# Cross-attention with a quantised FFN on one core: the order of the first batch's last projections, and the place where the FFN weights are made

## The chip, the cores and the metric

One Trainium2 chip, one of its cores, one launch. The metric is the device time of the launch in microseconds (us). Three runs of the kernel before took 498.59, 498.65 and 500.09 us, median 498.65.

## What is computed

x has 8 batches of 512 tokens with 256 features, the context 8 batches of 1024 keys. Cut to what matters, the reference is:

```
q = layernorm(x) @ w_q;  k = ctx @ w_k;  v = ctx @ w_v        # 16 heads of 64
scores = where(mask, -inf, q k^T / 8)
x = x + softmax(scores) v @ w_o
w = simulate_quantize_int4(kernel)         # a grid of max|kernel| / 7
h = layernorm(x)
x = x + h @ w + bias + (h @ a) @ b
```

The mask leaves the same short window of keys to every query, so the kernel works on 160 gathered keys a batch: 128 of its own, and 32 that lie with those of three other batches in one tile.

## The kernel before, in words

Every fp32 matrix is kept as two fp16 halves, a high and a low one, and a product is three matmuls. A projection, a transpose or a tail product is called an **item**. TensorE (PE) writes an item into one of three PSUM banks, ScalarE (ACT) copies the high half out, VectorE (DVE) subtracts it from the bank and writes the low half, and with that the bank is free for the item three later: `claim` waits for it. The items are `h` and `c` (the gathered keys turned over: shared rest, own keys), `x0`, `x1` (tokens turned over), `q0` to `q7`, `k0` to `k3`, `v0`, `v1` (values of the own keys), `r0`, `r1` (values of the rest); and in the tail of a tile of 128 queries `o0`, `o1`, `w`, `n`, `f`, of which `f` multiplies with the FFN weights.

The attention of a batch is cut into 16 **slots** (4 tiles of queries by 4 groups of 4 heads). In slot k PE makes the scores of slot k+2 (`scores`, L997) and the weighted values of slot k-3 (`weighted_values`, L929 and L1018), then the slot's items: projections of the next batch and tail items of a finished tile, by tables. Scores live in two buffers. The loop of a slot is: DVE takes the maxima (`maxima`, L812 and L816), ACT the exponentials (`exps`, L682), GpSimd (POOL) splits the probabilities into halves (`split_probs`, L589 to L595), a DMA on SyncE's queue (SP) turns them (L512), PE weighs the values, DVE divides (`normalise`, L878 and L879). Scores of slot k+2 wait for the exponentials of slot k, a third split for the DMA of the first, and weighted values k for normalise k-1.

Ahead of slot 0 stands a start with items in the order of the table `ALL_PROJ`, with scores, maxima and exponentials of slots 0 to 3 put behind some of them by name, and the layernorm of the second batch (`norm_apply`, L689, four tiles on ACT). Slots 0 and 1 then turn over the second batch's keys and tokens (`c`, `x0`, `x1`), slots 2 to 4 make its k.

The FFN weights are made on DVE: `ffn_grid` (L473 to L475) and `ffn_weights` (L483 to L486, which adds the product of the two low-rank matrices, `lora`), ACT makes their high half (L733) and DVE the low one (L901); the first item that needs them is `f` of the first tile in slot 14. Each engine runs its own instructions in order: what waits holds all behind it.

```
if s.k == 1:
    ffn_grid(dve)
if s.k == 3:
    ffn_weights(dve)
if s.k == 5:
    dve.wait_ge(split_hi, 5)
```

Of the kernel before, what the change touches and what calls it, by code (L numbers as in the profile page):

```python
# [37 lines left out]
def xattn_ffn(nc, x, ctx_in, mask, w_q, w_k, w_v, w_o, kern, bias, lora_a, lora_b, out):  # L38
# [21 lines left out]
    with es:  # L60
# [127 lines left out]
        attn = [f.take([HD]) for _ in range(2)]  # L188
        lora_at = Layout()
        lora_at.at = f.at  # L190
        lora = lora_at.take([DT, D])
        oT_hi = f.take([HT, P], fp16)
# [19 lines left out]
        t_rstd = f.take([1])  # L212
        t_shift = f.take([1])


# [131 lines left out]
        def item_evacuation(eng, kind, i, j, src, copy, scale_copy):  # L347
# [6 lines left out]
            if kind == "k":  # L354
# [23 lines left out]
        QUAD_ITEMS = {5: "h", 7: "r0", 11: "r1"}  # L378
        FIRST_PROJ = [["c", "x0"], ["x1"], ["k0", "k1"], ["k2"],
                      ["k3", "q0"], ["q1"], ["q2"], ["q3", "q4"],  # L380
# [8 lines left out]
        AHEAD = ["x0", "x1"] + [f"q{i}" for i in range(6)]  # L389
        ALL_PROJ = AHEAD + ["h", "c", "q6", "k0", "q7", "k1", "k2", "k3", "v0", "v1", "r0", "r1"]  # L390
        SPLIT = ("o0", "o1", "n")
# [176 lines left out]
        def fast_pool(pool):  # L568
# [34 lines left out]
            def slot(s):  # L603
# [11 lines left out]
                if s.u == 1 and s.norm_ahead:  # L615
                    pool.wait_ge(item_made, ALL_PROJ.index("c") + 1 if s.batch == 0 else items_at[s.k - 1 - NS] + 1)
                    gather(s.batch + 2)
# [17 lines left out]
        def fast_act(act):  # L635

            def item(s, i, name):
# [5 lines left out]
                if kind == "c":  # L643
                    own = slice(REST * ((s.batch + 1) % GROUP), REST * ((s.batch + 1) % GROUP + 1))
                    ins = nc.scalar.activation(cT_hi[:, :, 0:P], bank[:, 0:D].rearrange("p (d k) -> p d k", d=DT),
                                               ACT.Copy)
                    act.wait_ge(item_done, rest_ready(s.batch + 1))
                    nc.scalar.activation(cT_hi[:, :, P:WINDOW], rT_hi[:, :, own], ACT.Copy)
# [54 lines left out]
            for i, name in enumerate(ALL_PROJ):  # L703
                if i < len(AHEAD):
                    continue
                item(s, i, name)
                if name == "k0":
                    act.wait_ge(rows_made, 2)
                    for par in range(2):
                        nc.scalar.activation(v_hi[par][:, :, DH], ones_h[:, 0:H], ACT.Copy, scale=span[:, KEEP:KEEP + 1])  # L710
                    nc.scalar.activation(vs_hi[:, :, DH], ones_h[:, 0:H], ACT.Copy,
                                         scale=span[:, REST_KEEP:REST_KEEP + 1]).then_inc(keep_made, 1)
                if name == "k1":
                    exps(0)
                if name == "k3":
                    exps(1)
                if name in ("v1", "r1"):
                    half = int(name == "r1")
                    for t in range(ST // 2 * half, ST // 2 * (half + 1)):
                        norm_apply(t, 2)  # L720
                    exps(2 + half)

            def slot(s):
# [5 lines left out]
                if DEEP - 1 <= s.k < LAST - 1:  # L729
                    exps(s.k + 1)  # L730
                if s.k == 4:
                    act.wait_ge(ffn_made, 1)
                    nc.scalar.activation(f_ffn_hi, ffn_w[:, :, :], ACT.Copy).then_inc(split_hi, 1)  # L733
# [11 lines left out]
        def fast_dve(dve):  # L745
# [72 lines left out]
            for i, name in enumerate(ALL_PROJ):  # L818
                if i < len(AHEAD) - 2:
                    continue  # L820
                item(start, i, name)
                if name == "k1":
                    maxima(0)
                if name == "k2":
                    maxima(1)
                if name == "v0":
                    maxima(2)
                if name == "r0":
                    maxima(3)
                if name == "c":  # L830
                    for t in range(ST):
                        norm_stats(t, 32)
                if name == "k0":
                    norm_var()
# [50 lines left out]
            def slot(s):  # L885
# [7 lines left out]
                if DEEP - 1 <= s.k < LAST - 1:  # L893
                    maxima(s.k + 1)
                if s.k == 1:
                    ffn_grid(dve)
                if s.k == 3:
                    ffn_weights(dve)
                if s.k == 5:
                    dve.wait_ge(split_hi, 5)  # L900
                    nc.vector.tensor_tensor(f_ffn_lo, ffn_w[:, :, :], f_ffn_hi, ALU.subtract).then_inc(ffn_split, 1)  # L901
# [17 lines left out]
        def fast_pe(pe):  # L919
# [18 lines left out]
            def item(s, i, name):  # L938
# [3 lines left out]
                if kind == "c":  # L942
                    b = s.batch + 1
                    pe.wait_ge(gathered[b % 2], 16 * (b // 2 + 1))
# [77 lines left out]
            for i, name in enumerate(ALL_PROJ):  # L1022
                if i < len(AHEAD):
                    continue
                if name in ("k0", "v0"):
                    pe.wait_ge(split_lo[{"k0": 1, "v0": 2}[name]], 1)
                if name == "k0":
                    pe.wait_ge(item_done, ALL_PROJ.index("c") + 1)
                item(start, i, name)
                if name == "k1":  # L1030
                    scores(0)
                if name == "k2":
                    scores(1)
                if name == "v0":
                    scores(2)
                if name == "r0":
                    scores(3)
            pe.wait_ge(keep_made, 1)
# [612 lines left out]
```

## Time and profile before

| what | value |
|---|---|
| median of three runs | 498.65 us |
| the profiled execution's own time | 499.79 us |
| its span, first to last instruction | 496.5 us |
| granted TensorE clock, mean | 0.977 |
| PE busy | 449.6 us (91%) |
| DVE busy | 403.6 us (81%) |
| POOL busy | 398.5 us (80%) |
| ACT busy | 328.1 us (66%) |

The profiled execution is 1.14 us above the median, and 3.29 us of it lie outside its span. A share of busy time is a mean over stages, so the rows below are read by stretches. In a timeline the number in brackets is the idle time of the engine before the row, and what ended it.

### The profile page before, as it was taken

The page shows a single profiled execution, that of the slowest core. Times are in us where ns is not written, and L with a number is a line of the kernel's source. Part 1 is how long each engine was busy: PE and PEld are TensorE (multiplying, and loading weights), DVE is VectorE, ACT ScalarE, POOL GpSimd, SP SyncE. Part 2 cuts the span into 40 slices and gives each one's busy share as a digit, 9 for nine tenths or more (in the row PEclk, how much of TensorE's full clock was granted, in tenths as well). Part 3 has the DMA queues.
Part 4 walks back from the last instruction along what each step waited for, and adds up shares of the span by engine and source line. Part 5 has one row for each costly group of instructions (what it writes and reads, how often), then busy time and mean ns, then how long its engine had stood idle before and what let it go on. Part 6 is the DMA issues. An engine that isn't in the chain of part 4 may idle for free.

```text
span 496.5 us, 15468 instructions
## 1 busy us (share of the span) xinstructions
PE 449.6 (91%) x5855; PEld 326.8 (66%) x5855; DVE 403.6 (81%) x1110; ACT 328.1 (66%) x845; POOL 398.5 (80%) x659
## 2 busy tenths in 40 slices
PE   3777989999999999999999999999999999888884
PEld 1344756786766866777766866687667876566672
DVE  5886689987988989787988989888988888777762
ACT  5977566866577766776677766776677666655621
POOL 5787478999888978788788988798787977889941
PEclk9899799999999999999999999999999999999897
DMA  8602776697957996689758975899777976769971
GB/s 292 207 23 43 141 171 119 127 204 152 172 118 144 197 142 118 125 185 157 147 120 138 196 155 117 150 172 167 139 132 125 164 153 123 146 113 180 165 122 37
DMA packets 218817, 71.91 MB, mean 145 GB/s; under 512 B 202785, under 2 KB 216882, under 8 KB 218738
## 3 DMA queue, kind: packets, MB, share of 16 engines
q1 hardware_dynamic: 217680, 69.25, 73.0%
q0 software_dynamic: 480, 1.31, 0.9%
q8 instruction: 49, 0.80, 0.6%
q10 hardware_dynamic: 578, 0.30, 0.2%
q14 instruction: 30, 0.25, 0.2%
HBM read 14.71 MB, written 4.19 MB: 38 GB/s over the span
## 4 chain that ended last, share of the span: by engine, by line
PE 43%; DVE 26%; ACT 17%; POOL 8%; issue 4%; DMA 1%; DVEq 0%; POOLq 0%; ACTq 0%
PE ps_b L929 32%; ACT arena L682 8%; DVE ps_a L812 7%; PE ps_a L997 6%; DVE arena L805 4%; DVE arena L794 2%; ACT arena L661 2%; DVE arena L879 2%; POOL arena L589 2%; PE ps_b L1055 2%; POOL arena L593 2%; PE ps_b L1018 2%; ACT arena L633 1%; ACT arena L673 1%; DVE arena L816 1%
## 5 line engine op out<-in xcount | busy, mean ns | idle before, releaser
L929 PE MATMUL ps_b<-arena 128*128 128x65 f16 (+3 forms) x3324 | 320.8, 249 | 7.7 <-DVE arena L879 3.4
L929 PEld LDWEIGHTS ps_b<-arena 128*128 128x128 f16 x3324 | 222.0, 99 | 83.1 <-issue 6.4
L682 ACT ACTIVATE arena<-ps_a,arena 128x160 f32<-128x160 f32 x512 | 160.4, 397 | 92.6 <-DVE arena L816 84.1
L593 POOL TENSOR_TENSOR arena<-arena 128x512 f16<-128x512 f32 x128 | 147.9, 1155 | 0.0
L589 POOL CAST arena<-arena 128x512 f16<-128x512 f32 x128 | 78.0, 610 | 54.7 <-ACT arena L682 52.8
L812 DVE TENSOR_REDUCE ps_a<-ps_a 128x4 f32<-128x640 f32 x128 | 105.3, 823 | 0.0
L997 PE MATMUL ps_a<-arena 64*128 64x160 f16 x1536 | 76.5, 233 | 13.2 <-ACT arena L682 13.1
L997 PEld LDWEIGHTS ps_a<-arena 64*128 64x128 f16 x1536 | 50.9, 95 | 38.2 <-issue 20.9
L1018 PE MATMUL ps_b<-arena 128*128 128x65 f16 x512 | 72.1, 194 | 0.0
L879 DVE TENSOR_TENSOR arena<-ps_b,arena 128x256 f32<-128x256 f32 x128 | 54.3, 424 | 4.4
L805 DVE TENSOR_TENSOR arena<-ps_b,arena 128x512 f16<-128x512 f32 x60 | 41.1, 686 | 19.2 <-ACT arena L673 17.8
L699 ACT ACTIVATE arena<-ps_b 128x512 f16<-128x512 f32 x64 | 38.6, 603 | 26.4 <-PE ps_b L1055 26.4
L595 POOL TENSOR_TENSOR arena<-arena 128x128 f16<-128x128 f32 x128 | 54.5, 426 | 0.0
L590 POOL CAST arena<-arena 128x256 f16<-128x256 f32 x128 | 51.1, 399 | 0.0
L1018 PEld LDWEIGHTS ps_b<-arena 128*128 128x128 f16 x512 | 50.4, 99 | 0.0
L846 DVE TENSOR_TENSOR arena<-ps_b,arena 128x512 f16<-128x512 f32 x64 | 43.9, 686 | 5.7 <-DVE mask_u L871 1.0
L673 ACT ACTIVATE arena<-ps_b 128x512 f16<-128x512 f32 x58 | 35.0, 604 | 16.6 <-PE ps_b L929 15.5
L1055 PE MATMUL ps_b<-ident,arena 128*128 128x128 f32 x256 | 38.6, 274 | 0.6 <-DVE arena L879 0.5
L1055 PEld LDWEIGHTS ps_b<-ident,arena 128*128 128x128 f32 x256 | 30.2, 141 | 5.6 <-issue 0.8
L611 POOL TENSOR_TENSOR arena<-arena,neg_half 128x1 f32<-128x1 f32 x32 | 17.7, 552 | 17.4 <-DVE arena L867 17.1
L878 DVE RECIPROCAL arena<-ps_b 128x4 f32<-128x4 f32 x128 | 22.2, 174 | 3.0 <-PE ps_b L1018 2.7
L816 DVE TENSOR_SCALAR arena<-ps_a 128x4 f32<-128x4 f32 x128 | 20.7, 162 | 4.4
(142 smaller groups left out, 423.0 us busy)
## 6 DMA issues: line engine op xcount, KB each, us to landing
arena<-in_x_dram SPq DMA_DIRECT2D x8, 512.0 KB
mask_u<-in_x_dram SPq DMA_DIRECT2D x32, 128.0 KB, 2.9
out_dram<-mask_u SPq DMA_DIRECT2D x32, 128.0 KB, 2.7
arena<-arena SPq DMA_TRANSPOSE x128, 4.0
arena<-arena SPq DMA_DIRECT2D x24, 65.0 KB, 2.7
arena<-in_L_xattn_w_q_dram SPq DMA_DIRECT2D x1, 1024.0 KB, 8.4
arena<-in_L_xattn_w_k_dram SPq DMA_DIRECT2D x1, 1024.0 KB, 10.4
arena<-in_L_xattn_w_v_dram SPq DMA_DIRECT2D x1, 1024.0 KB, 12.0
```

The lines of the kernel that those rows point to most:

```text
L589: nc.gpsimd.tensor_copy(hi_main, main).then_inc(p_hi_made, 1)
L590: nc.gpsimd.tensor_copy(rests[:, :, 0:2, :], rest.unsqueeze(2).broadcast_to([P, GROUP, 2, REST])) \
L593: nc.gpsimd.tensor_tensor(lo_main, main, hi_main, ALU.subtract)
L595: nc.gpsimd.tensor_tensor(rests[:, :, 2, :], rest, rests[:, :, 0, :], ALU.subtract).then_inc(p_lo_made, 1)
L682: ins = nc.scalar.activation(probs[k % 2][:, h, :], p_scores[k % 2][:, h % 2, h // 2 * WINDOW:(h // 2 + 1) * WINDOW], ACT.Exp, bias=neg_ma ...
L805: ins = nc.vector.tensor_tensor(f_q[par][:, 1, j, :], bank[:, :], f_q[par][:, 0, j, :], ALU.subtract)
L812: link(nc.vector.tensor_reduce(p_max[k % 2].rearrange("p (i e) -> p e i", e=2), p_scores[k % 2][:, :, 0:2 * WINDOW].rearrange("p e (i k) - ...
L879: nc.vector.tensor_tensor(attn[k // NG % 2][:, k % NG * GROUP * DH:(k % NG + 1) * GROUP * DH] .rearrange("p (h d) -> p h d", h=GROUP), out ...
L929: mm = nc.tensor.matmul(dst, a, c, start=(first and at == 0), stop=(last and at == n - 1))
L997: mm = nc.tensor.matmul(p_scores[k % 2][:, e, i * WINDOW:(i + 1) * WINDOW], f_q[par][own, q_half, m, t * P:(t + 1) * P], f_k[par][own, k_h ...
L1018: mm = nc.tensor.matmul(dst, turn[:, 2, e, :], vr[par][:, h, :], start=False, stop=True)
L1055: mm = nc.tensor.transpose(bank[:, m * P:(m + 1) * P], attn[tile % 2][:, c * P:(c + 1) * P], ident[:, :])
```

## The change

The start's items are put in another order: `r0` and `r1` now come ahead of `v0` and `v1`, and a new last item `c1` turns over the second batch's keys, which slot 0 did before. Scores and exponentials of slots 2 and 3 hang on other names, and the four normalised tiles follow `k3` and `r1` instead of `v1` and `r1`. `ffn_grid`, `ffn_weights` and the low half move from slots 1, 3 and 5 to slots 6, 8 and 10, ACT's high half from slot 4 to slot 9. `lora` gets a place of its own in memory, where it shared one with the tiles' outputs.

```diff
-        lora_at = Layout()
-        lora_at.at = f.at
-        lora = lora_at.take([DT, D])
...
+        lora = f.take([DT, D])
...
-        FIRST_PROJ = [["c", "x0"], ["x1"], ["k0", "k1"], ["k2"],
+        FIRST_PROJ = [["x0"], ["x1"], ["k0", "k1"], ["k2"],
...
-        ALL_PROJ = AHEAD + ["h", "c", "q6", "k0", "q7", "k1", "k2", "k3", "v0", "v1", "r0", "r1"]
+        ALL_PROJ = AHEAD + ["h", "c", "q6", "k0", "q7", "k1", "k2", "k3", "r0", "r1", "v0", "v1", "c1"]
+        EXPS_BEHIND = {"k1": 0, "k3": 1, "v0": 2, "c1": 3}
+        SCORES_BEHIND = {"k1": 0, "k2": 1, "r0": 2, "v0": 3}
...
-                    pool.wait_ge(item_made, ALL_PROJ.index("c") + 1 if s.batch == 0 else items_at[s.k - 1 - NS] + 1)
+                    pool.wait_ge(item_made, ALL_PROJ.index("c1" if s.batch else "c") + 1 if s.batch < 2
+                                 else items_at[s.k - 1 - NS] + 1)
...
-                if name == "k1":
-                    exps(0)
-                if name == "k3":
-                    exps(1)
-                if name in ("v1", "r1"):
-                    half = int(name == "r1")
-                    for t in range(ST // 2 * half, ST // 2 * (half + 1)):
+                if name in ("k3", "r1"):
+                    for t in range(ST // 2 * (name == "r1"), ST // 2 * (1 + (name == "r1"))):
                         norm_apply(t, 2)
-                    exps(2 + half)
+                if name in EXPS_BEHIND:
+                    exps(EXPS_BEHIND[name])
...
-                if s.k == 4:
+                if s.k == 9:
                     act.wait_ge(ffn_made, 1)
...
-                if s.k == 1:
+                if s.k == 6:
                     ffn_grid(dve)
-                if s.k == 3:
+                if s.k == 8:
                     ffn_weights(dve)
-                if s.k == 5:
+                if s.k == 10:
                     dve.wait_ge(split_hi, 5)
...
-                if name in ("k0", "v0"):
-                    pe.wait_ge(split_lo[{"k0": 1, "v0": 2}[name]], 1)
+                if name in ("k0", "r0"):
+                    pe.wait_ge(split_lo[{"k0": 1, "r0": 2}[name]], 1)
...
-                if name == "k1":
-                    scores(0)
-                if name == "k2":
-                    scores(1)
-                if name == "v0":
-                    scores(2)
-                if name == "r0":
-                    scores(3)
+                if name in SCORES_BEHIND:
+                    scores(SCORES_BEHIND[name])
```

The start's last part on ACT, before: L682 is the exponentials of one slot (1, 2, 3), L661 v0 and v1, L669 r0 and r1, L689 two normalised tiles, L645 to L649 the keys `c`, L653 x0 and x1.

```order
L682 ACTIVATE arena<-ps_a,arena 128x160 x4
L661 ACTIVATE arena<-ps_b,span 128x8x64 x2
L689 ACTIVATE arena<-arena 128x256 x2
L682 ACTIVATE arena<-ps_a,arena 128x160 x4
L669 ACTIVATE arena<-ps_b,span 128x8x64 x2
L689 ACTIVATE arena<-arena 128x256 x2
L682 ACTIVATE arena<-ps_a,arena 128x160 x4
L645 ACTIVATE arena<-ps_b 128x2x128
L648 ACTIVATE arena<-arena 128x2x32
L649 ACTIVATE arena<-arena 128x2x32
L653 ACTIVATE arena<-ps_b 128x512 x2
```

The same part of ACT after the change, where most lines have other numbers: L684 exponentials, L671 r, L663 v, L691 normalised tiles, L647 to L651 the keys, L655 x0 and x1.

```order
L691 ACTIVATE arena<-arena 128x256 x2
L684 ACTIVATE arena<-ps_a,arena 128x160 x4
L671 ACTIVATE arena<-ps_b,span 128x8x64 x2
L691 ACTIVATE arena<-arena 128x256 x2
L663 ACTIVATE arena<-ps_b,span 128x8x64
L684 ACTIVATE arena<-ps_a,arena 128x160 x4
L663 ACTIVATE arena<-ps_b,span 128x8x64
L647 ACTIVATE arena<-ps_b 128x2x128
L650 ACTIVATE arena<-arena 128x2x32
L651 ACTIVATE arena<-arena 128x2x32
L684 ACTIVATE arena<-ps_a,arena 128x160 x4
L655 ACTIVATE arena<-ps_b 128x512 x2
```

All four normalised tiles stand ahead of the exponentials of slot 2, and the keys ahead of those of slot 3. PE's list has the same rows in the same places in both kernels; only the operands of two pairs of items and the waits differ.

DVE from the start's last low half to slot 3, before (L800 r1, L779 keys, L473 to L475 the grid, L785 x0 and x1, L788 k0, L812 and L816 maxima of slot 4, L483 to L486 the weights):

```order
L800 SCALAR_TENSOR_TENSOR arena<-ps_b,span,arena 128x8x64
L779 TENSOR_TENSOR arena<-ps_b,arena 128x2x128
L473 TENSOR_SCALAR ffn_scale<-ffn_scale 128x1
L474 RECIPROCAL ffn_scale<-ffn_scale 128x1
L475 TENSOR_SCALAR ffn_t<-ffn_w,ffn_scale 128x512
L785 TENSOR_TENSOR arena<-ps_b,arena 128x512 x2
L788 TENSOR_TENSOR arena<-ps_b,arena 128x320
L812 TENSOR_REDUCE ps_a<-ps_a 128x2x2
L816 TENSOR_SCALAR arena<-ps_a 128x4
L483 TENSOR_SCALAR ffn_w<-ffn_t 128x512
L484 TENSOR_SCALAR ffn_t<-ffn_w,ffn_scale 128x512
L486 TENSOR_TENSOR ffn_w<-ffn_t,arena 128x512
```

The same place after (L792 v1, L777 keys, L783 x0 and x1, L786 k, L810 and L814 maxima):

```order
L792 SCALAR_TENSOR_TENSOR arena<-ps_b,span,arena 128x8x64
L777 TENSOR_TENSOR arena<-ps_b,arena 128x2x128
L783 TENSOR_TENSOR arena<-ps_b,arena 128x512 x2
L786 TENSOR_TENSOR arena<-ps_b,arena 128x320
L810 TENSOR_REDUCE ps_a<-ps_a 128x2x2
L814 TENSOR_SCALAR arena<-ps_a 128x4
```

The six FFN rows are gone from here. DVE in slots 8 and 9 after (L803 low halves of q4 and then q5, L838 o1, L870 and L871 normalise 5, the second L810 and L814 the maxima of slot 10):

```order
L810 TENSOR_REDUCE ps_a<-ps_a 128x2x2
L814 TENSOR_SCALAR arena<-ps_a 128x4
L483 TENSOR_SCALAR ffn_w<-ffn_t 128x512
L484 TENSOR_SCALAR ffn_t<-ffn_w,ffn_scale 128x512
L486 TENSOR_TENSOR ffn_w<-ffn_t,arena 128x512
L803 TENSOR_TENSOR arena<-ps_b,arena 128x512
L838 TENSOR_TENSOR arena<-ps_b,arena 128x512
L870 RECIPROCAL arena<-ps_b 128x4
L871 TENSOR_TENSOR arena<-ps_b,arena 128x256
L803 TENSOR_TENSOR arena<-ps_b,arena 128x512
L810 TENSOR_REDUCE ps_a<-ps_a 128x2x2
L814 TENSOR_SCALAR arena<-ps_a 128x4
```

The three rows of the weights now stand between the maxima of slot 9 and the low half of q4.

## Rows read from the trace of the kernel before

**Rows 1.** Busy time by stretches, us: each engine's (instructions), then granted clock, DMA share, GB/s.
```profile
46.00:58.00 12.00, 8.84 (x88) 7.00 (x90) 9.08 (x19) 7.45 (x21) 6.97 (x12) 0.72 0.53 108
58.00:70.00 12.00, 10.36 (x150) 6.61 (x151) 8.40 (x19) 7.00 (x19) 7.79 (x13) 1.00 0.78 172
70.00:85.00 15.00, 14.74 (x177) 9.60 (x176) 13.74 (x43) 9.37 (x27) 11.96 (x21) 1.00 0.66 131
...
100.00:120.00 20.00, 19.11 (x294) 16.04 (x295) 16.57 (x48) 12.79 (x39) 19.48 (x33) 1.00 0.95 184
```

**Rows 2.** PE's timeline, 36 to 69 us: start, us, line, tile, [idle before, releaser].
```profile
37.01 1.00 PE L929 MATMUL ps_b<-arena 128*128 128x160 f16 x12
...
46.13 0.41 PE L946 MATMUL ps_b<-ident,arena 128*128 128x128 f32 x2 [0.18 <-issue]
48.78 1.39 PE L955 MATMUL ps_b<-ident,arena 128*128 128x128 f32 x8 [2.24 <-ACT arena L689]
...
64.87 0.59 PE L997 MATMUL ps_a<-arena 64*128 64x160 f16 x12 [1.12 <-ACT arena L682]
...
68.32 0.59 PE L997 MATMUL ps_a<-arena 64*128 64x160 f16 x12 [0.35 <-ACT arena L682]
```

**Rows 3.** The chain that ended last, 48 to 55 us: start, us, what.
```profile
48.84 1.25 ACT arena L682 x4
...
50.69 0.42 DVE arena L779
...
51.41 1.11 DVE ffn_t L475
52.54 0.70 DVE arena L785
53.29 1.78 PE ps_b L929 x12
```

**Rows 4.** The same chain, the slots' loop: first k, then q.
```profile
58.04 0.45 ACT arena L656
58.51 0.49 DVE arena L788
...
67.01 1.01 ACT arena L682 x4
...
68.14 0.62 ACT arena L673
68.78 0.69 DVE arena L805
...
70.44 1.25 ACT arena L682 x4
```

**Rows 5.** DVE's timeline: the FFN rows, then two rows of slots 7 and 8.
```profile
55.08 0.42 DVE L483 TENSOR_SCALAR ffn_w<-ffn_t 128x512 f32<-128x512 f32 x1
55.53 0.49 DVE L484 TENSOR_SCALAR ffn_t<-ffn_w,ffn_scale 128x512 f32<-128x512 f32 x1
56.06 0.69 DVE L486 TENSOR_TENSOR ffn_w<-ffn_t,arena 128x512 f32<-128x512 f32 x1
...
63.45 0.85 DVE L901 TENSOR_TENSOR arena<-ffn_w,arena 128x512 f16<-128x512 f32 x1
...
68.78 0.69 DVE L805 TENSOR_TENSOR arena<-ps_b,arena 128x512 f16<-128x512 f32 x1 [1.26 <-ACT arena L673]
...
72.22 0.69 DVE L805 TENSOR_TENSOR arena<-ps_b,arena 128x512 f16<-128x512 f32 x1 [0.66 <-ACT arena L673]
```

**Rows 6.** POOL's timeline: the splits around the grid, and that of slot 14.
```profile
51.07 1.15 POOL L593 TENSOR_TENSOR arena<-arena 128x512 f16<-128x512 f32 x1
...
56.76 0.61 POOL L589 CAST arena<-arena 128x512 f16<-128x512 f32 x1 [3.97 <-ACT arena L682]
...
92.18 0.61 POOL L589 CAST arena<-arena 128x512 f16<-128x512 f32 x1 [0.94 <-ACT arena L682]
```

**Rows 7.** SP's DMA queue: the values of the rest laid out for the first batch.
```profile
49.55 2.61 SPq L523 DMA_DIRECT2D arena<-arena  x3
```

More of the change, by code:

```diff
@@ L643, in item @@
                 if kind == "c":
-                    own = slice(REST * ((s.batch + 1) % GROUP), REST * ((s.batch + 1) % GROUP + 1))
+                    b = s.batch + 1 + j
+                    own = slice(REST * (b % GROUP), REST * (b % GROUP + 1))
                     ins = nc.scalar.activation(cT_hi[:, :, 0:P], bank[:, 0:D].rearrange("p (d k) -> p d k", d=DT),
                                                ACT.Copy)
-                    act.wait_ge(item_done, rest_ready(s.batch + 1))
+                    act.wait_ge(item_done, rest_ready(b))
                     nc.scalar.activation(cT_hi[:, :, P:WINDOW], rT_hi[:, :, own], ACT.Copy)
@@ L821, in fast_dve @@
                 item(start, i, name)
-                if name == "k1":
-                    maxima(0)
-                if name == "k2":
-                    maxima(1)
-                if name == "v0":
-                    maxima(2)
-                if name == "r0":
-                    maxima(3)
+                if name in SCORES_BEHIND:
+                    maxima(SCORES_BEHIND[name])
                 if name == "c":
@@ L942, in item @@
                 if kind == "c":
-                    b = s.batch + 1
+                    b = s.batch + 1 + j
                     pe.wait_ge(gathered[b % 2], 16 * (b // 2 + 1))
@@ L1029, in fast_pe @@
                 item(start, i, name)
-                if name == "k1":
-                    scores(0)
-                if name == "k2":
-                    scores(1)
-                if name == "v0":
-                    scores(2)
-                if name == "r0":
-                    scores(3)
+                if name in SCORES_BEHIND:
+                    scores(SCORES_BEHIND[name])
             pe.wait_ge(keep_made, 1)
```

## The prediction

> **What bounds the kernel now.** I read the busy time by stretches first [rows 1]. From 100 to 120 us POOL is busy for 19.48 of 20 us and PE for 19.11, and nothing stands still for long; from 46 to 58 PE is busy for only 8.84 of 12. So the start of the slots is where time can be found, and it is found for the whole kernel: every engine is driven by the ones before it, no load from outside sets a date later on, so if all engines reach slot 14 earlier by the same amount, the end comes earlier by that.
>
> The second view is PE's timeline [rows 2]. After the keys `c` at 46.13 PE stands 2.24 us until the last normalised tile is there (released by L689), and two slots later it still waits 1.12 and 0.35 us for exponentials. The mean clock of 46 to 58 us is 0.72 [rows 1], that is 12 x 0.28 / 0.5 = 6.7 us at 1.2 GHz instead of 2.4. The price is seen on one item: 12 matmuls of 160 columns take 1.00 us at 37.01 [rows 2] and 1.78 at 53.29 [rows 3].
>
> The third is the chain of waits [rows 3, 4]: exponentials of slot 3 at 48.84, the keys' low half at 50.69, then the grid (L475, 1.11 us) in front of x0's low half at 52.54, and only then k1 at 53.29. Later the chain goes round the loop of a slot: exponentials, high half of the slot's first item, its low half, maxima, exponentials again, 70.44 - 67.01 = 3.43 us where that item is a q [rows 4]. Where it is a k, the two halves take 0.45 and 0.49 instead of 0.62 and 0.69, in starts some 0.4 less: 3.05 us.
>
> **The change, the start.** Up to 45.9 us nothing moves: r0 and r1 take the places of v0 and v1 on all engines, with the same shape. ACT's first two normalised tiles fit ahead of the exponentials of slot 1, which wait for maxima there. From then on:
>
> - All normalised tiles are ready before the exponentials of slot 2, so that x0 need not wait for one: it can follow the new `c1`, which takes the 0.41 us of `c` at 46.13 [rows 2]. x0 runs at 46.6, and x1 when v1's low half frees its bank, about 48.1 by my walk (an r or v half on DVE is as long as x0's 0.70 [rows 3], and v1's is the fifth piece of DVE's queue there). PE's longest pause is then some 0.9 us.
> - ACT copies the keys (three copies, 50.09 to 50.69 before [rows 3], 0.6 us) ahead of the exponentials of slot 3, which start when their maxima and these copies are done, about 47.9 instead of 48.84 [rows 3], and give ACT free 1.13 later (68.14 - 67.01 [rows 4]), at 49.0. x0's high half (to its low half 0.64, as a q's [rows 4]) and low half (0.70 [rows 3]) follow, without the grid between: 50.4. This frees k1's bank; k0 has run before, from 49.3.
> - k1 therefore starts at 50.4 instead of 53.29 [rows 3], a gain of 2.9, and takes 1.00 instead of 1.78 if the clock stays up: gain 3.7 at its end.
> - Its high half and the maxima give the exponentials of slot 4 at 52.3. Two loops with a k item and one with a q: 52.3 + 3.05 + 3.0 + 3.45 = 61.8 for those of slot 7, against 67.01 [rows 4]. The further 1.5 us come from the weights (0.42 + 0.49 + 0.69 [rows 5]), the low half (0.85) and ACT's high half, which stood inside these loops in slots 3 to 5.
>
> PE follows: scores of slot 9 at 63.05 against 68.32 [rows 2]. **Gain of the start: 5.2 us** on all engines. What runs beside it is early enough: the three DMAs of the rest wait for r1, now done at 45.9 instead of just ahead of 49.55 [rows 7], and their 2.61 us end well ahead of the first weighted values at 51.8. The keys of `c1` are gathered by the first instruction of POOL behind the start, long before. Only SP's transposes of slots 5 and 6 gain less than the rest, by up to 2 us, and have three slots until PE needs them. `lora`'s own place, and the other names in POOL's wait, cost nothing: it is the same event.
>
> **The change, slots 6 to 10.** The six FFN instructions now stand where DVE is busy 13.74 of 15 us [rows 1]. In the times of before:
>
> - Grid, behind the maxima that release the exponentials at 67.01: from 51.11 to 52.54 before [rows 3], 1.4 us, now ahead of an idle time of 1.26 [rows 5]. It delays the next by 0.2 at most. POOL waits for exponentials just then, and L475's 1.11 us was measured while POOL's L593 ran [rows 6]; its like L484 took 0.49 while POOL stood 3.97 us [rows 5, 6]. The grid then takes 0.9 and delays nothing.
> - Weights, behind the maxima that follow the low half at 72.22: 0.42 + 0.49 + 0.69 = 1.6 us [rows 5]. The idle 0.66 lies ahead of them, none behind, so q4's and o1's low halves, normalise 5 and the maxima of slot 10 all come 1.6 later. PE's weighted values 6 wait for normalise 5, a new stall of about 1.6, and w of the first tile behind them.
> - Low half, behind the maxima of slot 11: 0.77 to the next start [rows 5], of which 0.2 fall into waits. ACT's high half lies in idle time of ACT.
>
> Between 0 (all in idle time of others) and 1.5 + 1.6 + 0.8 = 3.9 us (nothing hidden, and 1.5 for the grid with its small steps) I take 0 + 1.6 + 0.5 = **2.1 us**, near the rows of idle time. It is carried on: the split of slot 14 starts 0.94 us after POOL fell idle [rows 6], released by exponentials which hang on these maxima, and behind it POOL is full [rows 1].
>
> What the row of 1.11 us shows, that DVE and POOL disturb each other, the Trainium skill says too (GPSIMD Engine Reference, Key points): POOL shares its SBUF interfaces with VectorE, and VectorE instructions that use two ports or have two SBUF inputs contend with it. By the rule the weights lose the cover that they had, since POOL stood still under L483 to L486 and works in slots 8 to 10; what that makes is the second rival.
>
> **Sum.** -5.2 + 2.1 = -3.1 us: 499.79 - 3.1 = 496.7 for an execution like the profiled one (span 493.4). That one lies 1.14 above the median, so I forecast 498.65 - 3.1 = **495.6 us** for the median.
>
> **The rivals.**
>
> 1. The clock falls at the start all the same. For it: 6.7 us at the low level before, and x0 and x1 still run with pauses. Against it: an idle 1.12 us ahead of 64.87 [rows 2] left the clock of 58 to 70 at 1.00 [rows 1], and the new pause is shorter. k1, the scores of slot 5 and k2 would run at half speed, and the loops with k lose 1.8 us of the 5.2: net -1.3, 497.4 us. Chance 0.13.
> 2. Contention in slots 8 and 9. If L483 and L484 take 0.6 more each, as L475 did, and L486 as long as L901's 0.85 [rows 5], the cost is 2.1 + 0.6 + 0.6 + 0.16 = 3.5: net -1.7, 496.9 us. Against it: by the walk only L483 meets the end of a split, and the other two fall into a POOL wait of about 1 us. Chance 0.10.
> 3. All FFN work is hidden, because POOL and not DVE sets the pace from slot 10: net -5.2, 493.4 us. Against it: POOL still waits 0.94 at 92.18. Chance 0.08.
> 4. **Slower.** PE's new stall in slots 9 to 11 takes the clock down, as the stall of 2.24 us did, for as long: 6.7 us at half, 3.35 us lost, while DVE's work is paid in full, 3.9: -5.2 + 3.9 + 3.35 = +2.0, 500.7 us. It decides as soon as the granted clock of these slots is below 1.00. For it: a stall of 1.6 us is near 2.24. Against it: PE is busy 14.74 of 15 us there [rows 1]. Chance 0.07.
>
> **How the numbers follow.** The forecast has 0.62. A change under 0.3% (1.5 us) can't be told from none. Faster by more: 0.57 of the forecast's 0.62, 0.08 of rival 3, 0.06 of rival 2 and 0.04 of rival 1, together 0.75; within 0.3%: 0.05 + 0.04 + 0.09 = 0.18; slower: 0.07. The range 494.0 to 498.2 leaves out rivals 3 and 4 (0.15) and little else; it takes in 497.4 with the spread of the runs.
>
> **What would show it.** Right: no row of PE idle over 1.2 us between 46 and 60 us, the clock there at 1.00, the scores of slot 9 near 63; weighted values 6 waiting about 1.6 us for L871 near 72; the split of slot 14 near 89. The start is wrong if k1 starts after 51.5; the cost is wrong if the maxima of slot 10 come less than 1 or more than 2.5 us later against those of slot 7 than before. A clock below 1.00 near 72 would mean rival 4.

## The result, and the profile after

The changed kernel takes **497.72 us** (median of 20 runs, 495.59 to 499.62); the kernel before, beside it, 499.66 (20 runs, 497.08 to 502.52). The ratio is 0.9968, its 95% interval 0.9953 to 0.9983: faster by 0.3%, some 1.6 us by the ratio. Forecast were 495.6 us and a gain of 3.1. The direction holds and the time lies in the range, but only about half of the gain arrived.

The profiled execution lasted 497.66 us with a span of 494.3, against 499.79 and 496.5 before. Busy time by stretches, columns as in [rows 1]:

```profile
46.00:58.00 12.00, 10.50 (x140) 7.25 (x140) 9.02 (x21) 9.13 (x28) 9.14 (x16) 1.00 0.75 142
58.00:70.00 12.00, 11.06 (x148) 6.88 (x148) 9.89 (x24) 7.53 (x21) 9.44 (x16) 1.00 1.12 183
70.00:85.00 15.00, 12.82 (x168) 8.67 (x166) 14.47 (x43) 8.84 (x24) 11.62 (x20) 1.00 0.68 116
100.00:120.00 20.00, 19.13 (x295) 15.84 (x293) 16.60 (x49) 12.37 (x35) 19.49 (x33) 1.00 0.95 178
```

From 46 to 58 us PE works 10.50 us instead of 8.84, at a clock of 1.00 instead of 0.72; from 70 to 85 it has lost 1.92 us of work, and DVE, at 14.47 of 15, is the engine nearest to full there. PE's timeline after, where before's is [rows 2]:

```profile
37.70 0.59 PE L989 MATMUL ps_a<-arena 64*128 64x160 f16 x12
...
47.97 0.63 PE L947 MATMUL ps_b<-ident,arena 128*128 128x128 f32 x4 [0.42 <-DVE arena L792]
49.36 0.66 PE L947 MATMUL ps_b<-ident,arena 128*128 128x128 f32 x4 [0.77 <-DVE arena L792]
...
50.47 2.01 PE L921 MATMUL ps_b<-arena 128*128 128x160 f16 x24
...
64.30 0.59 PE L989 MATMUL ps_a<-arena 64*128 64x160 f16 x12 [0.52 <-ACT arena L684]
...
73.34 0.25 PE L921 MATMUL ps_b<-arena 128*128 128x65 f16 x3 [1.59 <-DVE arena L871]
...
80.31 0.25 PE L921 MATMUL ps_b<-arena 128*128 128x65 f16 x3 [0.34 <-DVE arena L871]
```

The first row is the scores of slot 0. The pause of 2.24 us is gone: x0 waits 0.42 and x1 0.77, both for values' low halves, and k0 and k1 run as one row of 2.01 us. The new stall of 1.59 us ahead of weighted values 6 is the price of the FFN weights. DVE's timeline shows them (before: [rows 5], and the grid in [rows 3]):

```profile
62.88 0.14 DVE L473 TENSOR_SCALAR ffn_scale<-ffn_scale 128x1 f32<-128x1 f32 x1
63.06 0.16 DVE L474 RECIPROCAL ffn_scale<-ffn_scale 128x1 f32<-128x1 f32 x1
63.26 0.49 DVE L475 TENSOR_SCALAR ffn_t<-ffn_w,ffn_scale 128x512 f32<-128x512 f32 x1
...
64.77 0.69 DVE L803 TENSOR_TENSOR arena<-ps_b,arena 128x512 f16<-128x512 f32 x1 [0.34 <-ACT arena L675]
...
69.74 0.42 DVE L483 TENSOR_SCALAR ffn_w<-ffn_t 128x512 f32<-128x512 f32 x1
70.19 0.53 DVE L484 TENSOR_SCALAR ffn_t<-ffn_w,ffn_scale 128x512 f32<-128x512 f32 x1
70.76 0.69 DVE L486 TENSOR_TENSOR ffn_w<-ffn_t,arena 128x512 f32<-128x512 f32 x1
...
76.78 0.78 DVE L893 TENSOR_TENSOR arena<-ffn_w,arena 128x512 f16<-128x512 f32 x1
```

After the grid DVE still waits 0.34 us: it is hidden. Behind the weights and behind the low half (L893) stands no idle time. The split of slot 14 in POOL's timeline (before: [rows 6], 92.18):

```profile
90.17 0.61 POOL L589 CAST arena<-arena 128x512 f16<-128x512 f32 x1 [1.05 <-ACT arena L684]
```

To compare executions I cut each at two instructions: PE's scores of slot 0, and this split. The first is, before:

```profile
36.49 0.59 PE L997 MATMUL ps_a<-arena 64*128 64x160 f16 x12
```

So before they stand at 36.49 and 92.18, after at 37.70 and 90.17. The **middle** between them went from 55.69 to 52.47 us: 3.22 gained, where -5.2 + 2.1 = -3.1 was forecast. The **tail** from the split to the end of the span went from 404.3 to 404.1. But slot 0 itself starts 1.21 us later, in code that the change doesn't touch. DVE's timeline of the setup, after:

```profile
14.51 2.11 DVE L1524 TENSOR_SCALAR span<-span 128x2 f32<-128x2 f32 x1
19.92 0.23 DVE L1530 TENSOR_SCALAR key_rows<-batch_row,span 128x8 int32<-128x8 f32 x1
24.42 1.41 DVE L1537 TENSOR_SCALAR key_rows<-batch_row,span 128x2 int32<-128x2 f32 x1
```

and POOL's:

```profile
14.47 4.22 POOL L464 TENSOR_TENSOR arena<-arena 128x1024 f16<-128x1024 f32 x2 [3.20 <-ACT arena L634]
20.46 1.20 POOL L556 DMA_INDIRECT arena<-in_ctx_dram,key_rows  x1 [1.77 <-DVE key_rows L1530]
```

The same two instructions before:

```profile
14.36 0.23 DVE L1538 TENSOR_SCALAR span<-span 128x2 f32<-128x2 f32 x1
14.44 4.22 POOL L464 TENSOR_TENSOR arena<-arena 128x1024 f16<-128x1024 f32 x2 [3.32 <-ACT arena L633]
```

The first of the DVE rows after, two elements wide, lasts 2.11 us. Before it started at 14.36 and took 0.23. It now starts 0.04 us behind POOL's L464 instead of 0.08 ahead of it, and ends with the first of POOL's two instructions; the gathers behind it come 1.45 us later.

### The profile page after: what moved, and what is told of

It is laid out like the page before. It is cut to its first block, busy times and chain, and to the rows that moved or that the text cites. A ratio compares the mean times of both kernels' runs of the same rounds, so it can differ in the third digit from the quotient of the medians.

```text
span 494.3 us, 15468 instructions
## 1 busy us (share of the span) xinstructions
PE 446.5 (90%) x5855; PEld 324.4 (66%) x5855; DVE 405.5 (82%) x1110; ACT 326.9 (66%) x845; POOL 398.9 (81%) x659
## 4 chain that ended last, share of the span: by engine, by line
PE 42%; DVE 30%; ACT 14%; POOL 8%; issue 4%; DMA 1%; DVEq 0%; POOLq 0%; ACTq 0%
PE ps_b L921 32%; ACT arena L684 8%; DVE ps_a L810 7%; PE ps_a L989 6%; DVE arena L803 4%; ACT arena L663 2%; DVE arena L792 2%; DVE arena L871 2%; POOL arena L589 2%; PE ps_b L1041 2%; DVE arena L758 2%; POOL arena L593 2%; ACT arena L675 2%; PE ps_b L1010 1%; DVE arena L814 1%
## 5 line engine op out<-in xcount | busy, mean ns | idle before, releaser
L684 ACT ACTIVATE arena<-ps_a,arena 128x160 f32<-128x160 f32 x512 | 159.6, 396 | 92.2 <-DVE arena L814 82.5
L593 POOL TENSOR_TENSOR arena<-arena 128x512 f16<-128x512 f32 x128 | 148.5, 1160 | 0.0
L810 DVE TENSOR_REDUCE ps_a<-ps_a 128x4 f32<-128x640 f32 x128 | 105.3, 822 | 0.0
L989 PE MATMUL ps_a<-arena 64*128 64x160 f16 x1536 | 75.4, 231 | 12.9 <-ACT arena L684 12.9
L989 PEld LDWEIGHTS ps_a<-arena 64*128 64x128 f16 x1536 | 50.3, 94 | 37.8 <-issue 20.7
L871 DVE TENSOR_TENSOR arena<-ps_b,arena 128x256 f32<-128x256 f32 x128 | 54.3, 424 | 4.4
L701 ACT ACTIVATE arena<-ps_b 128x512 f16<-128x512 f32 x64 | 38.5, 602 | 27.5 <-PE ps_b L1041 27.5
L803 DVE TENSOR_TENSOR arena<-ps_b,arena 128x512 f16<-128x512 f32 x60 | 41.1, 686 | 18.7 <-ACT arena L675 17.4
L595 POOL TENSOR_TENSOR arena<-arena 128x128 f16<-128x128 f32 x128 | 54.8, 428 | 0.0
L838 DVE TENSOR_TENSOR arena<-ps_b,arena 128x512 f16<-128x512 f32 x64 | 43.9, 685 | 5.7 <-DVE mask_u L863 1.0
L814 DVE TENSOR_SCALAR arena<-ps_a 128x4 f32<-128x4 f32 x128 | 20.7, 162 | 4.4
L870 DVE RECIPROCAL arena<-ps_b 128x4 f32<-128x4 f32 x128 | 22.1, 173 | 2.2 <-PE ps_b L1010 1.8
```

Source lines behind the costliest of these rows:

```text
L593: nc.gpsimd.tensor_tensor(lo_main, main, hi_main, ALU.subtract)
L595: nc.gpsimd.tensor_tensor(rests[:, :, 2, :], rest, rests[:, :, 0, :], ALU.subtract).then_inc(p_lo_made, 1)
L684: ins = nc.scalar.activation(probs[k % 2][:, h, :], p_scores[k % 2][:, h % 2, h // 2 * WINDOW:(h // 2 + 1) * WINDOW], ACT.Exp, bias=neg_ma ...
L803: ins = nc.vector.tensor_tensor(f_q[par][:, 1, j, :], bank[:, :], f_q[par][:, 0, j, :], ALU.subtract)
L810: link(nc.vector.tensor_reduce(p_max[k % 2].rearrange("p (i e) -> p e i", e=2), p_scores[k % 2][:, :, 0:2 * WINDOW].rearrange("p e (i k) - ...
L871: nc.vector.tensor_tensor(attn[k // NG % 2][:, k % NG * GROUP * DH:(k % NG + 1) * GROUP * DH] .rearrange("p (h d) -> p h d", h=GROUP), out ...
```

## The experiments

My theory: the middle gains 5.2 by the order and pays 2.1 for the FFN pieces, as forecast; the rest of the difference lies outside it, in when executions start their slots and in TensorE's clock. The rival: the order is worth less, or the FFN costs more, than the forecast says. A run is judged by its middle and tail as well as by its time, since times of one kernel spread over more than 5 us.

### Both kernels once more

No edit.

> The kernel before, unchanged, once more, for its clock and its setup. Clock theory (the change always moves the work by 3.2 us, as the two traces show from the first scores on, but the time also hangs on where the TensorE clock falls, and that differs between executions of one kernel): the stretch from 46 to 60 us is not always at 0.50 for 6.7 us; where it is shorter, scores of slot 9 come earlier than 31.8 us behind those of slot 0, and the time is 1 to 2 us under 499.8. Setup theory (executions differ ahead of the first scores, because small DVE instructions of two columns sometimes stand until a POOL instruction ends): scores of slot 0 start anywhere between 36.5 and 38.5 us, at whole steps of about 1.2 us, and everything behind moves with them.

> The changed kernel, unchanged, once more. Clock theory: in part of the executions the clock falls behind the new stall near 73 us or in the pauses at 47 to 50 us, mean clock 0.977 instead of 0.984 and a time 1 to 2 us longer; scores of slot 9 stay 26.6 us behind those of slot 0, the split of slot 14 between 52.5 us (clock up) and 54.5 (clock down). Setup theory: the distance of the split of slot 14 from the scores of slot 0 is 52.5 in any execution, and only the start of the scores of slot 0 varies, by 1.2 us or more.

Measured: before 500.16 us, ratio 1.0009 (0.9985 to 1.0033), middle 55.63; after 497.63, ratio 0.9966 (0.9943 to 0.9989), middle 52.53 and tail 405.1, 1.0 longer than in the profiled execution. This time after has the early slot 0 (36.37), its two-element instruction taking 0.23 us, and before the late one (37.63). Before's is not the setup instruction, which took 0.23 there as well. It is PE's row of projections ahead of slot 0, here in before's profiled execution and then in this one:

```profile
32.13 4.42 PE L929 MATMUL ps_b<-arena 128*128 128x512 f16 x36 [0.16 <-DVE arena L805]
...
32.12 5.58 PE L929 MATMUL ps_b<-arena 128*128 128x512 f16 x36
```

The granted clock from 30 to 38 us was 1.00 in the first and 0.79 in the second. So two things move slot 0, and neither belongs to one kernel: the long wait of the two-element instruction (before has it in `e12_before_look`, 2.04 us), a race with POOL that an execution wins or loses, and a fall of the clock near 31 us. Over the 17 profiled executions, edited kernels included, slot 0 starts at 36.4 to 36.6 with neither (5), at 37.3 to 37.7 with the wait alone (5), at 37.6 to 38.2 with the fall alone (5), and at 38.5 and 39.3 with both (2). The middle repeats within 0.06 us.

### Each half of the change alone

`e3_start_only` is after with the FFN pieces back in their old slots; `e4_ffn_only` is before with them in the new ones (and with `lora`'s own place).

```diff
-                if s.k == 6:
+                if s.k == 1:
                     ffn_grid(dve)
-                if s.k == 8:
+                if s.k == 3:
                     ffn_weights(dve)
-                if s.k == 10:
+                if s.k == 5:
                     dve.wait_ge(split_hi, 5)
```

> The new order of the start, with the FFN weights left in slots 1, 3, 4 and 5. My steps: the grid finds 1.1 us of idle DVE in slot 1 and costs 0.4, the weights find 0.7 in slot 3 and cost 0.9, the low half costs 0.1: scores of slot 9 about 28.0 us behind those of slot 0 (26.6 with the whole change, 31.8 before), the split of slot 14 about 51.9 behind (52.5 with the change, 55.7 before): 0.6 us faster than the whole change. If the place of the FFN work is what gives the start its gain, it is slower than the change by 1 us or more.

> The old order of the start, with the FFN weights moved to slots 6, 8, 9 and 10. My steps: k1 still waits for k0 on a slow PE, so that the grid's 1.4 us give back 0.4; the high and low halves give back 1.3; the weights nothing, since k2 waits for PE; cost in slots 8 to 10 is 2.0: the split of slot 14 about 56.0 us behind the scores of slot 0, the time within 0.5 us of before. If instead the cost is hidden, 1.5 us faster; if the clock falls behind the stall in slot 9 too, 1 to 2 us slower.

Measured: the start alone 498.76 us, ratio 0.9989 (0.9967 to 1.001), middle 53.22; the FFN move alone 499.66, 1.0008 (0.9982 to 1.0035), middle 55.50. The start alone missed what I had expected of it, a middle of 51.9. DVE's timeline of `e3_start_only`:

```profile
50.54 0.69 DVE L783 TENSOR_TENSOR arena<-ps_b,arena 128x512 f16<-128x512 f32 x1 [1.10 <-ACT arena L655]
51.15 0.14 DVE L473 TENSOR_SCALAR ffn_scale<-ffn_scale 128x1 f32<-128x1 f32 x1
51.33 0.16 DVE L474 RECIPROCAL ffn_scale<-ffn_scale 128x1 f32<-128x1 f32 x1
51.53 1.04 DVE L475 TENSOR_SCALAR ffn_t<-ffn_w,ffn_scale 128x512 f32<-128x512 f32 x1
52.60 0.69 DVE L783 TENSOR_TENSOR arena<-ps_b,arena 128x512 f16<-128x512 f32 x1
```

With the old slot numbers the grid stands between the low halves of x0 and x1, where no idle time is left, takes 1.04 us instead of 0.49, and delays x1's low half by 1.45. The parts don't add: -2.47 and -0.19 alone, -3.22 together. The move of the FFN pieces is worth 0.75 us beside the new start and 0.19 beside the old. The 0.19 is not the move's alone: the clock from 46 to 58 us was 0.86 in `e4_ffn_only` and 0.72 in the execution of before that it is held against. Against one of before whose clock stays up (`e12_before_look`, middle 54.76) the FFN move alone is 0.74 longer.

### The start's pause filled, without the change

`e5_before_warm` is before with nine matmuls into the third bank ahead of x0. They repeat work that is overwritten, so the result is unchanged.

```diff
+                    if s.k == 0 and name == "c":
+                        pe.wait_ge(lora_copied, 1)
+                        for n in range(9):
+                            nc.tensor.matmul(p_out[:, :], wt(0, 0)[:, n % 2, 0:P], xT_hi[:, n % 2, :],
+                                             start=True, stop=True)
```

> The kernel before with nine extra matmuls of 512 columns (0.22 us each, 2.0 us in all) between the keys c and x0, written to a PSUM bank that nobody reads yet. They leave the computation as it is and fill the pause of 2.24 us, so that the clock has no pause to fall in. Clock theory: in every execution the clock stays at 1.00 from 46 to 60 us, scores of slot 9 come 29.5 to 31 us behind those of slot 0 (31.8 before), and the time is 0.9 us (by my walk along DVE's chain, which then bounds) to 2.4 us (by the difference of before's own executions with a mean clock of 0.983 and more, 498.1 us, against those of 0.978 and less, 500.5) under the mean of before. Setup theory: no difference from before beyond what its extra matmuls cost, 0 to 0.3 us.

Measured: 498.9 us, ratio 1.0 (0.9975 to 1.0024); the clock from 46 to 58 is 1.00 and the middle 54.77, 0.92 less. So the clock alone is 0.9 of the start's gain in the profiled execution, and the order itself the larger part. The time shows no gain that stands out of the noise, where 0.9 to 2.4 us had been expected. The tail was 402.57, not 404.3, which nobody had changed: the first hint at what follows.

### The FFN pieces spread over slots 5 to 8

`e6_spread` is after with four pieces, each right behind `normalise`, one a slot; the rounding (L478) is cut off from the weights, and ACT's high half stands in slot 6.

```diff
+                if s.k == 5:
+                    ffn_grid(dve)
+                if s.k == 6:
+                    ffn_round(dve)
+                if s.k == 7:
+                    ffn_weights(dve)
+                if s.k == 8:
+                    dve.wait_ge(split_hi, 5)
+                    nc.vector.tensor_tensor(f_ffn_lo, ffn_w[:, :, :], f_ffn_hi, ALU.subtract).then_inc(ffn_split, 1)
```

> The changed kernel with its FFN work cut up and put behind normalise into the idle time that DVE showed there: the grid in slot 5 (1.09 us idle), the first of the weights' three instructions in slot 6 (0.65), the other two in slot 7 (1.24), ACT's high half at the end of slot 6, the low half in slot 8 (0.65). If the FFN work costs what it adds to a full DVE, 2.0 us, as the traces say: nothing is left of PE's wait of 1.59 us at the weighted values of slot 6, the split of slot 14 comes 50.5 us behind the scores of slot 0 (52.5 in the change), and the time falls by 1.5 to 2.0 us to about 496. If POOL sets the pace from slot 10 in any case (the third rival), or if contention with POOL makes the pieces longer, less than 0.7 us.

Measured: **494.85 us, ratio 0.9915 (0.9887 to 0.9942)**, middle 50.55. Its DVE timeline, the rounding and the weights:

```profile
60.73 0.42 DVE L478 TENSOR_SCALAR ffn_w<-ffn_t 128x512 f32<-128x512 f32 x1
61.54 0.69 DVE L807 TENSOR_TENSOR arena<-ps_b,arena 128x512 f16<-128x512 f32 x1 [0.39 <-ACT arena L679]
...
63.63 0.48 DVE L488 TENSOR_SCALAR ffn_t<-ffn_w,ffn_scale 128x512 f32<-128x512 f32 x1
64.14 0.69 DVE L490 TENSOR_TENSOR ffn_w<-ffn_t,arena 128x512 f32<-128x512 f32 x1
64.97 0.69 DVE L807 TENSOR_TENSOR arena<-ps_b,arena 128x512 f16<-128x512 f32 x1
```

The rounding leaves 0.39 us of DVE's wait, the other two just fill one. The middle is 1.92 below after's, so the FFN pieces cost at least 1.9 us in the change, close to the forecast's 2.1. This version beats both kernels. Not all of that is the place of the FFN pieces: the tail is 402.6 us here, 1.5 below after's, since the clock did not fall near 430 us, of which more below.

### The setup's race, and the stalls of slots 9 to 11

`e7_after_cols` and `e8_spread_cols` cut the two-element instructions of the setup into one-element ones, on after and on spread. `e9_after_warm` repeats scores and transposes so that PE has work in its new pauses. The first three lines of the edit are from `e7_after_cols`, the last two from `e9_after_warm`.

```diff
-            link(nc.vector.tensor_scalar(span[:, SLOT:SLOT + 2], span[:, SLOT:SLOT + 2], col(START), None, ALU.add))
+            nc.vector.tensor_scalar(col(SLOT), col(SLOT), col(START), None, ALU.add)
+            link(nc.vector.tensor_scalar(col(SLOT + 1), col(SLOT + 1), col(START), None, ALU.add))
...
-                for i in range(2):
+                for i in [0, 1] * (4 if k == 11 else 1):
```

> The changed kernel with the setup's two DVE instructions of two columns (span 128x2 and key_rows 128x2) written as instructions of one column each. Setup theory: they then take 0.15 us each at any moment instead of 0.23 or 1.4 to 2.2, scores of slot 0 start at 36.4 in each execution, the mean falls by 0.6 us and the spread of the runs gets narrower. If such a wait is hidden in the end (the first key rows and POOL's gathers only), nothing changes beyond 0.2 us.

> Both edits together: the spread FFN work and the setup of one column. If both theories hold, about 495.4 us, that is 2.0 + 0.6 us under the changed kernel; if only the spread pays, as that one alone.

> The changed kernel with PE's new pauses filled by repeated work that gives the same values: the scores of slot 11 are made four times over (1.5 us more, in the wait of 1.59 us for normalise 5), the transposes of c1 and x0 twice (0.3 and 0.5 us, in the pauses of 0.42 and 0.77). Clock theory, for the part that the timed runs lack against the trace: in part of the changed kernel's executions (7 of 32 have a mean clock of 0.978 or less, and 499.0 us instead of 497.4) the clock falls at these pauses. Then the filled kernel has hardly any execution of that kind and a mean 0.3 to 0.8 us lower. If the clock falls only in the last batches (near 432 and 467 us, as in the traces), the times stay the same within 0.3 us, or rise by what the extra work costs, 0 to 0.3.

Measured: 498.46 us, ratio 0.9989 (0.9963 to 1.0015); 493.96, 0.9905 (0.9875 to 0.9936); 497.24, 0.9953 (0.9929 to 0.9977). In `e8_spread_cols` the one-element instructions started at 14.54 and 14.66, behind POOL's L464 at 14.44, and took 0.21 and 0.20 us: they did not wait. Slot 0 starts at 36.58 in the first but at 38.02 in the second, where the clock from 30 to 38 us was 0.79; so the race is not all that moves it, and neither time shows a gain that can be told from its kernel's without the edit. The 0.6 us that I had expected of `e7_after_cols` did not come. With PE filled, after's middle is 52.44 against 52.47: the stall of 1.59 us costs DVE's time alone and nothing by the clock. The mean of these runs is 0.45 us below after's, uncertain by 0.5. The profiled one has a mean clock of 0.977 and yet 1.00 from 46 to 85 us, so a low mean clock does not say that the clock fell at the new pauses.

### More single executions

No edit, only to see how often the clock falls where.

> One more look at the changed kernel. Scores of slot 9 are 26.6 us behind those of slot 0 and the split of slot 14 52.5, as in the two looks so far, unless the clock falls between 46 and 85 us: then up to 2 us more. From the split of slot 14 to the end it is 404.1 to 405.1 us if the clock falls near 430, and 402.6 if it does not.

> One more look at the kernel before. If its mean clock is 0.983 or more (a third of its executions, 498.1 us instead of 500.5): either the stretch from 50 to 58 us is at 1.00, and the split of slot 14 comes 54.8 us behind the scores of slot 0, as with the extra matmuls, instead of 55.7; or that is as before and the clock stays up near 432 us, with 402.6 us from the split to the end instead of 404.3. If the clock is 0.977, both are as in the two looks so far.

> As the run before it: one more look at the kernel before, to be told apart by the same two distances.

Measured: 496.46, 500.1 and 498.15 us. The first has middle 52.54 and tail 404.2, the second 55.85 and 404.6; the clock fell near 430 in the first and at both places in the second. The third is the case that was missing: a kernel before whose clock stays up. Its busy time by stretches:

```profile
46.00:58.00 12.00, 7.62 (x103) 5.30 (x100) 9.30 (x20) 8.62 (x24) 7.05 (x11) 1.00 0.51 102
...
432.00:436.00 4.00, 3.70 (x52) 3.17 (x52) 2.76 (x8) 2.55 (x10) 3.78 (x7) 1.00 0.55 107
```

and PE's timeline of the same execution:

```profile
49.69 1.40 PE L955 MATMUL ps_b<-ident,arena 128*128 128x128 f32 x8 [2.23 <-ACT arena L689]
...
52.08 1.00 PE L929 MATMUL ps_b<-arena 128*128 128x160 f16 x12 [0.47 <-DVE arena L779]
...
432.30 0.59 PE L997 MATMUL ps_a<-arena 64*128 64x160 f16 x12 [1.62 <-ACT arena L682]
```

The pause of 2.23 us is the one of [rows 2], yet k1 takes 1.00 us, not 1.78, and the middle is 54.76, as where I had filled that pause. Near 432 the pause of 1.62 us is followed by a clock of 1.00; in the profiled execution of before the same stretch has 0.59:

```profile
432.00:436.00 4.00, 3.59 (x38) 2.78 (x39) 2.86 (x8) 2.00 (x7) 3.67 (x7) 0.59 0.54 104
```

The tail of this execution is 402.62 us, 1.7 shorter. Set slot by slot against the profiled one, it differs by at most 0.1 us up to slot 110 and by 1.6 to 1.7 from slot 116 on: all of it is this one fall. In all six executions of the changed kernel profiled so far (three of them with edits elsewhere), the clock did fall near 430. It did not in the two of the spread version, though PE has the same pause there; PE's row and the stretch in `e6_spread`:

```profile
428.32 0.59 PE L995 MATMUL ps_a<-arena 64*128 64x160 f16 x12 [1.62 <-ACT arena L688]
```

```profile
428.00:432.00 4.00, 3.68 (x52) 3.16 (x52) 2.79 (x8) 2.54 (x10) 3.76 (x7) 1.00 0.55 106
```

### The pause near 430 filled

Seven matmuls of 512 columns at the end of slot 112, into a bank that nobody reads, in before, after and spread. Nothing of the computation changes.

```diff
+                if s.k == LAST - NS:
+                    spare_bank = claim(Slot(s.k + 1), 0)
+                    for n in range(7):
+                        nc.tensor.matmul(spare_bank[:, :], wt(0, 0)[:, n % 2, 0:P], xT_hi[:, n % 2, :],
+                                         start=True, stop=True)
```

> The kernel before, with seven matmuls of 512 columns in TensorE's pause of 1.62 us near 432 us, into a bank that nobody reads yet; nothing of the computation is changed. If the clock's fall there is what lengthens the stretch from slot 14 to the end, that stretch is 402.6 us in each execution (404.3 where it falls), the granted clock is 1.00 from 425 to 440, and the time some 1.2 below the kernel before (498.4). If the fall is not the cause, the stretch is 404.3 still and the time within 0.4 of the kernel before.

> The changed kernel with the same seven matmuls at the same place. If the fall near 430 us is in nearly all executions of the changed kernel and costs 1.7: the stretch from slot 14 is 402.6, the time some 1.6 below the changed kernel (496.1), and 2.3 to 2.8 below before_tail. If the fall does not explain the missing part of the gain: 1.8 below before_tail or less.

> The version with the feed-forward pieces spread over slots 5 to 8, with the same seven matmuls. Middle 50.55 as in the spread version, stretch from slot 14 402.6, time 492.9 to 494.0, 5 to 6.5 below the kernel before. If the fall is not the cause: as the spread version, 494.8.

The stretch after 432 us in `e13_before_tail`:

```profile
428.00:432.00 4.00, 3.63 (x43) 2.34 (x42) 3.62 (x9) 3.22 (x10) 2.68 (x5) 1.00 0.79 124
432.00:436.00 4.00, 3.90 (x52) 3.06 (x51) 3.16 (x8) 2.54 (x9) 3.37 (x7) 1.00 0.57 115
```

and in `e14_after_tail`:

```profile
428.00:432.00 4.00, 3.52 (x52) 2.21 (x49) 3.66 (x10) 2.66 (x9) 2.87 (x6) 1.00 0.99 173
432.00:436.00 4.00, 4.00 (x57) 3.38 (x55) 2.78 (x11) 1.96 (x7) 3.55 (x6) 1.00 0.65 123
```

There is no fall, and the tails are 402.5, 402.5 and 402.8 us, as expected. For the spread version that is no test: without the filler its tail was 402.6 already. In `e13_before_tail` the start's pause, 2.22 us, was not filled, yet the clock from 46 to 58 us is 1.00 and the middle 54.64: a second execution like `e12_before_look`'s at that place. In times: before_tail 499.0 us, ratio 0.9991 (0.9962 to 1.002), where I had expected 498.4; after_tail **496.32, 0.9932 (0.99 to 0.9964)**; spread_tail **494.08, 0.987 (0.984 to 0.9899)**. After_tail lies 2.75 us below before_tail by the means, where 2.3 to 2.8 were expected and 1.84 lie between the kernels without the filler; but with 8 and 12 runs that difference is uncertain by 1.6, so the times alone don't settle it. The traces say more. In before, after and their variants other than spread, the clock fell behind this pause in ten of twelve profiled executions, and with the pause filled in neither of two. So the fall hangs on the pause, as far as two executions show it, and costs 1.6 to 1.7 us.

## Why the prediction was wrong

**What bounds the kernel** held: PE's pause and the late k1 were the place, and from slot 14 on the two kernels' traces run side by side, within some 0.2 us, where the clock does the same in both.

**The start** held to a few tenths. Set back by the 1.21 us of slot 0, x0 and x1 ran at 46.8 and 48.2 (forecast 46.6 and 48.1), the exponentials of slot 7 at 61.8 (61.8), the scores of slot 9 at 63.1 (63.05). From slot 0 to those scores it took 31.83 us before and 26.60 after: 5.23 gained of 5.2 forecast. Of the signs that were named, none spoke against it: no pause over 1.2, clock at 1.00, k1, the second half of the row of 2.01 us, at 51.5 or 50.3 set back (50.4), and the split of slot 14 at 90.17, 89.0 set back (89).

**The FFN pieces** held too, piece by piece: the grid hidden with L475 at 0.49, the weights 1.5 (forecast 1.6) with a stall of 1.59, the low half the rest. Counted from the exponentials of slot 7, the maxima of slot 10 came 1.5 us later than before and those of slot 12 2.0 later; spread, with a middle 1.9 shorter, agrees. Rivals 1, 3 and 4 fell with it, and rival 2 as well, though its mechanism exists: L475 took 1.11 us beside L593 before and 1.04 in `e3_start_only`, but 0.49 in the change, where POOL stood for nearly all of it. The Trainium skill's rule in the GPSIMD Engine Reference (Key points), that VectorE and POOL contend for SBUF, agrees with these rows; in slot 8 it cost L484 only 0.04, and POOL's L595 beside it took 0.67 instead of 0.43.

**The sum** is the step that failed: "That one lies 1.14 above the median, so I forecast 498.65 - 3.1". It takes 1.14 off as a constant and gives every execution the gain of the profiled one, 3.1, as if with slot 14 "the end comes earlier by that" each time. The runs showed two errors in it:

1. The kernel before does not run alike each time. In the profiled execution the clock fell at the start and near 432, and the gain against it is 3.2 in the middle. In one like `e12_before_look` it does neither, and there middle and tail together are 457.4 us, against 456.6, 457.6 and 456.7 in the three profiled executions of the changed kernel: a gain of 0.4 by their mean. So 0.9 of the 5.2, what k1's "1.00 instead of 1.78" brings, is there to be gained only where the clock had fallen, and the tail, which the sum leaves as it is, is 1.5 to 2.5 us longer in the changed kernel than in such an execution. Grouped by the mean clock of the whole execution, 34 of 116 runs of before lie above 0.982, with a mean of 497.9; 19 of 32 of after do, with 497.4, which is 0.55 less. The 67 runs of before up to 0.978 have 500.7. With a gain of 3.1 for the first kind (the three with both falls have 460.1 on the mean) and 0.4 for the second, and between 67 and 82 of 116 executions of the first, the mean gain would be 2.0 to 2.4. That the share of each kind is as the mean clock says is argued, not shown: `e13_before_tail`, its second pause filled, had neither fall and 0.981, `e4_ffn_only` both and 0.981 too.
2. The median of three runs was a low draw. All 136 runs of before have a median of 499.8 us; 498.65 lies 1.1 below it. The forecast time was too low by that much whatever the gain.

Over all plain runs the means are 499.60 (136 runs) and 497.77 (32), a gain of 1.84 +- 0.42 us. The 0.2 to 0.6 between this and 2.0 to 2.4 lies for the most part within that uncertainty and is not settled. The clock also falls near 455, 465 and 488 in both kernels, at places that change from execution to execution, and slot 0 starts anywhere from 36.4 to 38.5 us in either, by the wait and the fall named above; I found no way to count these in runs without a profile.

That 497.72 lies inside the range is luck: its upper end stood there for rival 1 (497.4), which did not happen, and both errors of the sum pull the same way.

The profiled execution itself closes: -3.22 in the middle, +1.21 ahead of slot 0, -0.2 in the tail make -2.2, and its span went from 496.5 to 494.3.

## What to carry to other kernels

Before making a sum against one profiled execution, look whether the execution is typical: if the runs spread by 1% and the profile has a clock fall worth a third of the gain, price the change for an execution with the fall and for one without. Pieces of work that an engine may do at any time cost least here where that engine already waits, right behind the step whose consumer comes last: the same pieces cost some 2.0 us in a block in front of a low half and about 0.1 one a slot behind `normalise` (the start's 5.23 less the 55.69 - 50.55 that spread gained). The two moves here share DVE's queue, and their gains did not add, so that trying one alone said little.

## What the runs showed of the hardware that was not expected

- The same pause does not always take TensorE's clock down: 2.24 us of idle PE at 46 to 49 us led to 0.72 in the profiled execution of before (2.23 and 2.20 us to 0.73 and 0.72 in two others), and 2.23 us at the same place to 1.00 in `e12_before_look`. Behind the pause of 1.62 us near 430 the clock fell in ten executions and did not in four (`e5_before_warm`, `e6_spread`, `e8_spread_cols`, `e12_before_look`). With the first pause filled it stayed up in `e5_before_warm`, with the second in `e13_before_tail` and `e14_after_tail`.
- A VectorE instruction on two elements lasted 2.11 us instead of 0.23, until the POOL instruction that had started 0.04 us earlier was done; the second one (L1537) 1.41. Before and after, a start 0.1 us earlier or later against POOL went with it. The Trainium skill (SBUF — State Buffer, SBUF: two separate sides) calls the port pair that VectorE and POOL share an exclusive lock: a POOL instruction, or a VectorE instruction that uses two ports or has two SBUF inputs, holds it for its whole length if it starts first, and the other waits. The waits to the end of POOL's instruction agree. That the two-element instruction uses two ports no run here shows, and the order of the starts is not the whole of it: in `e4_ffn_only` and `e15_spread_tail` the VectorE row begins 0.05 and 0.02 us ahead of POOL's and lasts 2.19 and 2.17 us all the same.
